# Narrow attention in a six-stage decoder: scores on 32 rows of the array instead of 128

### What does this kernel compute?

```python
# L0_xattn: cross attention with ctx; a key above the diagonal counts as zero
scores = jnp.einsum('bhqd,bhkd->bhqk', qp, kp) / math.sqrt(HD) * math.log(b)
scores = scores - jnp.max(scores, axis=-1, keepdims=True)
num = jnp.exp(jnp.where(causal, -jnp.inf, scores))
attn = num / (jnp.sum(num, axis=-1, keepdims=True) + 1.0)
...
# L0_ffn: the causal self-attention ahead of its mixture of experts
scores = jnp.einsum('bqhd,bkhd->bhqk', q, k) / jnp.sqrt(jnp.float32(HEAD_DIM))
attn = jax.nn.softmax(jnp.where(causal, scores, jnp.finfo(scores.dtype).min), axis=-1)
out = jnp.einsum('bhqk,bkhd->bqhd', attn, v).reshape(B, S, D)
```

### What does the change do?

A new constant `slot_of` (128 x 4) marks which of the four heads in its group of 32 rows a row belongs to. GpSimd makes one product a batch in place of four: `kgroup`, in which rows 32g to 32g+31 hold the masked keys of group g's four heads. TensorE multiplies, for each group, only those 32 rows of query and masked keys; the four products go to the four banks as before. In the causal stage the mask products of the four groups follow after all four score products, in place of one after each. The semaphore `masked` counts batches, not groups.

```diff
+            for r in range(G):
+                make(nc.gpsimd.tensor_copy(slot_of[32 * r:32 * r + 32, :], head_of[32 * r:32 * r + 32, HG * r:HG * r + HG]))
...
+        kgroup = [hb(f"kgroup{p}", [P, HG, P]) for p in range(2)]
...
                     pe.wait_ge(s["q"], b + 1 + s.past["q"])
+                    pe.wait_ge(s["masked"], b + 1 + s.past["masked"])
                     for g in range(G):
-                        pe.wait_ge(s["masked"], G * b + g + 1 + s.past["masked"])
                         if later(b, 1):
                             pe.wait_ge(s["shifted"], G * (b - 1) + g + 1 + s.past["shifted"])
-                        mm = nc.tensor.matmul(bank[:, g, :], qT[p1][:, :], wide[p1][:, HG * g:HG * g + HG, :],
-                                              start=True, stop=s.cross)
-                        if not s.cross:
-                            mm = nc.tensor.matmul(bank[:, g, :], ident16[:, :], future[:, :, :], start=False, stop=True)
-                        mm.then_inc(s["score_ps"], 1)
+                        r = slice(32 * g, 32 * g + 32)
+                        mm = nc.tensor.matmul(bank[:, g, :], qT[p1][r, :], kgroup[p1][r, :, :], start=True, stop=s.cross)
+                        if s.cross:
+                            mm.then_inc(s["score_ps"], 1)
+                    if not s.cross:
+                        for g in range(G):
+                            nc.tensor.matmul(bank[:, g, :], ident16[:, :], future[:, :, :], start=False,
+                                             stop=True).then_inc(s["score_ps"], 1)
...
                     pool.wait_ge(s["k"], b + 1 + s.past["k"])
-                    for g in range(G):
-                        if later(b, 2):
-                            pool.wait_ge(s["score_ps"], G * (b - 2) + g + 1 + s.past["score_ps"])
-                        nc.gpsimd.tensor_tensor(
-                            wide[p0][:, HG * g:HG * g + HG, :], kT[p0][:, :].unsqueeze(1).to_broadcast([P, HG, P]),
-                            head_of[:, HG * g:HG * g + HG].unsqueeze(2).to_broadcast([P, HG, P]),
-                            ALU.mult).then_inc(s["masked"], 1)
+                    if later(b, 2):
+                        pool.wait_ge(s["score_ps"], G * (b - 1) + s.past["score_ps"])
+                    nc.gpsimd.tensor_tensor(
+                        kgroup[p0][:, :, :], kT[p0][:, :].unsqueeze(1).to_broadcast([P, HG, P]),
+                        slot_of[:, :].unsqueeze(2).to_broadcast([P, HG, P]), ALU.mult).then_inc(s["masked"], 1)
```

More of the change, by code:

```diff
@@ L135, in decoder @@
         head_of = sb("head_of", [P, H])
+        slot_of = sb("slot_of", [P, HG])
         future = sb("future", [P, HG, P], BF16)
@@ L278, in decoder @@
         FIRST_CONSTS = 4
-        CONSTS = 14
+        CONSTS = 18
         def pe_load(pe):
@@ L709, in before @@
             def before(k):
-                if k in ("masked", "score_ps", "shifted", "probs", "clean", "turn_ps", "probsT", "chain"):
+                if k in ("score_ps", "shifted", "probs", "clean", "turn_ps", "probsT", "chain"):
                     return G * NB
```

### What does the profiler show before the change?

The page is one execution under the profiler, slowest core; times in us unless marked ns, Lnnn a source line. Parts: engine busy times, 40 slices in busy tenths (PEclk is TensorE's granted clock), DMA queues, the critical chain, the costliest instruction groups (busy, mean ns, idle before and its releaser), DMA issues.

```text
span 1246.1 us, 24199 instructions
## 1 busy us (share of the span) xinstructions
PE 1102.1 (88%) x8039; PEld 907.3 (73%) x8039; DVE 655.8 (53%) x1698; ACT 595.9 (48%) x1189; POOL 385.2 (31%) x517
## 2 busy tenths in 40 slices
PE   4667999859999978999999677999999969999996
PEld 3464655636666666999999456999999868999995
DVE  4856777747777764122221575666666673111116
ACT  3434666636555533444334353666666634444441
POOL 2326777635555432000010122333333360000001
PEclk9978999979999968999999798999999979999998
DMA  5000000000000010000000000000000010100001
GB/s 153 1 1 13 8 8 6 1 1 2 1 0 0 1 51 18 18 18 18 17 1 1 1 1 12 6 6 5 4 4 2 1 34 2 34 18 17 17 18 34
DMA packets 24799, 17.20 MB, mean 14 GB/s; under 512 B 1990, under 2 KB 22300, under 8 KB 24732
## 3 DMA queue, kind: packets, MB, share of 16 engines
q1 hardware_dynamic: 24156, 16.05, 4.3%
q10 hardware_dynamic: 576, 0.26, 0.1%
HBM read 15.26 MB, written 1.05 MB: 13 GB/s over the span
## 4 chain that ended last, share of the span: by engine, by line
PE 74%; DVE 9%; ACT 7%; issue 6%; POOL 3%; DMA 1%; DVEq 0%; SPq 0%; ACTq 0%; POOLq 0%
PE bank L1619 18%; PE bank L759 9%; PE bank L1320 5%; PE bank L1607 5%; PE bank L1608 5%; PE bank L1609 5%; PE bank L1281 4%; PE bank L784 3%; PE bank L815 3%; ACT probsT L860 3%; PE bank L1306 2%; PE bank L1337 2%; PE bank L1293 2%; PE bank L839 1%; PE bank L762 1%
## 5 line engine op out<-in xcount | busy, mean ns | idle before, releaser
L1709 ACT ACTIVATE hidden<-bank,cols 128x512 f32<-128x512 f32 x256 | 170.2, 688 | 229.2 <-PE bank L1609 228.7
L1619 PEld LDWEIGHTS bank<-w,hidden 128*128 128x128 f32 x2048 | 237.6, 192 | 4.3
L1619 PE MATMUL bank<-w,hidden 128*128 128x128 f32 x2048 | 238.5, 275 | 0.0
L952 POOL TENSOR_TENSOR wide<-kT,head_of 128x512 f32<-128x512 f32 x128 | 129.0, 1039 | 78.6 <-ACT kT L884 40.8
L759 PE MATMUL bank<-wide,qT 128*128 128x512 f32 x256 | 129.1, 617 | 2.2 <-issue 1.4
L1439 POOL TENSOR_TENSOR probs<-probs,den 128x512 f32<-128x512 f32 x64 | 65.8, 1040 | 162.2 <-DVE den L1476 162.2
L1607 PE MATMUL bank<-tokensT_hi,w_hi 128*128 128x512 f32 x256 | 108.6, 424 | 7.0 <-ACT hidden L1709 3.6
L1919 DVE SCALAR_TENSOR_TENSOR y<-bank,gates,y 128x128 f32<-128x128 f32 x128 | 36.1, 345 | 149.2 <-PE bank L1619 148.8
L1919 DVE SCALAR_TENSOR_TENSOR x<-bank,gates,x 128x128 f32<-128x128 f32 x128 | 36.1, 344 | 141.6 <-PE bank L1619 141.1
L1739 POOL CAST w_hi<-w 128x512 fp32r<-128x512 f32 x16 | 10.1, 632 | 322.5 <-DVE w L1843 166.6
L853 ACT ACTIVATE probs<-probs 128x512 f32<-128x512 f32 x128 | 77.2, 632 | 66.6 <-DVE probs L986 65.9
(11 more groups left out here) (297 smaller groups left out, 1973.8 us busy)
## 6 DMA issues: line engine op xcount, KB each, us to landing
w_rows<-in_L_ffn_fc_w SPq DMA_DIRECT2D x16, 256.0 KB, 2.9
w<-in_L_ffn_W SPq DMA_DIRECT2D x16, 256.0 KB, 3.0
ctx_rows<-in_ctx SPq DMA_DIRECT2D x32, 64.0 KB, 1.8
out<-x SPq DMA_DIRECT2D x4, 256.0 KB, 2.3
x<-in_x SPq DMA_DIRECT2D x1, 768.0 KB, 8.0
rows<-in_L_xattn_Wq SPq DMA_DIRECT2D x1, 512.0 KB
rows<-in_L_xattn_Wk SPq DMA_DIRECT2D x1, 512.0 KB
x_v<-in_L_xattn_Wv SPq DMA_DIRECT2D x1, 512.0 KB, 7.7
```

The costliest lines, as they stand in the source:

```text
L952: nc.gpsimd.tensor_tensor(wide[p0][:, HG * g:HG * g + HG, :], kT[p0][:, :].unsqueeze(1).to_broadcast([P, HG, P]), head_of[:, HG * g:HG * g ...
L1619: mm = nc.tensor.matmul(quarters(4 + c % 2)[:, t, :], hidden[c % 2][:, f, t * P:(t + 1) * P], w2[p][:, f, :], start=(f == 0), stop=(f == F ...
L1709: nc.scalar.activation(hidden[c % 2][:, f, :], bank[:, f, :], ACT.Gelu, bias=cols[:, bass.ds(col0 + f, 1)]).then_inc(s["hidden"], 1)
```

### What were the times without the change?

| what | value |
|---|---|
| median of 3 runs (lowest to highest) | 1247.09 us (1245.51 to 1251.07) |
| span of the profiled execution | 1246.1 us |
| TensorE busy, whole span | 1102.1 us (88%) |
| VectorE, ScalarE, GpSimd busy | 655.8, 595.9, 385.2 us |
| scores, line 759, of that on TensorE | 129.1 us, 256 records of 617 ns |
| masked keys, line 952, on GpSimd | 129.0 us, 128 records of 1039 ns |
| score products on the chain that ended last | 9% of the span |

### What was predicted before the run?

The prediction took TensorE to set the pace of both attention stages, with the wait for `merged` limiting the gain. Savings of 5 us (cross), 9 us (causal) and 3 us (cross start) made 17, giving 1230 us, between 1217 and 1247.

### Did it help?

The kernel now needs 0.56% more time.

The changed kernel took 1253.85 us (median of 17 runs, 1244.61 to 1260.17) against 1246.75 us before (17 runs, 1244.06 to 1251.07). The ratio is 1.0056, with a 95% interval of 1.0040 to 1.0073: it is slower by about 0.6%, where 1230 us and a gain had been forecast.

The account below looks back on a forecast made before the run.

Parts of the forecast that it names:

- That the four row groups run side by side and the scores fall to about 1 us: TensorE, score products: on disjoint rows the four groups overlap, so scores fall from 3.44 us to about 0.9 to 1.1.
- That little of this lies on the path, since `merged` is waited for next: TensorE after the scores: at most 0.33 us a cross batch and 1.08 a causal batch go before waiting for `merged`.
- The 5 us put down for the cross stage: Cross stage: 15 batches at 0.33 us each, 5 us saved.
- That the time not worked would just be waited: Both attention stages: beyond 0.33 us a cross batch and 1.08 a causal batch, the wait for `merged` takes over.
- That the causal stage gains 0.6 us a batch, 9 us in all: Causal stage: of at most 1.08 us a batch, 0.6 kept because masks follow all scores; 15 batches, 9 us.
- a delay of 0.2 us: Causal stage: first group ready after about 1.3 us instead of 1.08, or later if weight loads stretch it.
- That 3 us are saved at the start of the cross stage by three masked-key products fewer: Start of cross stage: four masked-key products of GpSimd (4.03 us) become one, saving 3 us.
- The strongest way to slower, row groups that do not overlap: First causal group 2.6 us later, each causal batch 1.5 us longer: 24 us against 8 saved, 1263 us; slower 0.16.

### Why was the prediction wrong?

The forecast was 1230 us, a gain of 17; the changed kernel took 1253.85 us against 1246.75 before. The main cause of the measured outcome is TensorE's clock. The change took about 2.3 us of score products out of each cross batch, and TensorE then stood idle for as long, waiting for VectorE's `merged`. After that wait it ran at half clock, for some 3.6 us in the batch that was looked at closely; the mean granted clock of the stage was 0.82 (1.00 before), and the cross stage grew by 17.4 us. With the gap filled by products that nobody reads, and all else as in the changed kernel, the clock was 1.00 again and the kernel took 1239.17 us, against 1247.01 before in the same series.

- *That the four row groups run side by side and the scores fall to about 1 us.* Right: 1.14 us against 3.60 before, both read in the timeline, and up to 1.48 us in other batches. The Trainium skill, "TensorE: Matmul & The Clock Gate", section "Measured speedup vs the span model", has 3.07 times for four row groups of this size; here 3.60 / 1.14 is 3.2.
- *That little of this lies on the path, since `merged` is waited for next.* Right, and even less lay on it. The prediction read 0.33 us a cross batch from the moment `merged` was ready (189.02) to the end of the scores. But the pieces of TensorE's work overlap: the transposition of `merged` began at 189.18 us, 0.16 us after `merged` was ready. At full clock, with the gap filled, a cross batch of the middle takes 9.7 to 9.8 us, before 9.5 to 9.8. The 5 us put down for the cross stage were zero (139.43 us from its first to its last `merged`, 138.65 before).
- *That the time not worked would just be waited.* This is the step that failed. The sum took "TensorE waits for `merged`" as free and had no term for the clock. Before the change the clock was 1.00 in both stages with TensorE busy for 113 of 125 us of the cross stage; the sum kept that clock while it took 2.3 us of work out of each cross batch. Against the same program with the gap filled, the lost clock cost 16.7 us in the cross stage and 2.3 us in the causal stage, more than the whole forecast gain.
- *That the causal stage gains 0.6 us a batch, 9 us in all.* The sum came out about right, in part by luck. With the gap filled, and so at full clock, the stage took 147.61 us from its first to its last `merged`, 9.5 less than before (157.08); in the changed kernel it took 149.86, 7.2 less. A middle batch gained only about 0.4 us (10.26 to 10.49 us, before 10.67 to 10.85). The first and last ones gained more, the very last 2.4 us (6.59, before 9.01), which the sum did not foresee. In the batches read, the first group of scores reached VectorE 1.5 to 1.8 us after the scores start, before 1.3 to 1.4, because the causal masks are now added behind all four score products; a delay of 0.2 us had been forecast.
- *That 3 us are saved at the start of the cross stage by three masked-key products fewer.* Not for that reason, and only a third of it came. Of the four masked-key products TensorE had waited for the first alone: from the start of the masked keys to that of the scores it was 1.2 us before and after, and before the change TensorE worked at half clock without a gap from there on (busy for all of 100.5 to 105 us). What became shorter is the first batch's scores themselves, 2.09 us in place of 6.25. But behind them TensorE waited 3.09 us for VectorE's `normed`, and from the first masked keys to the first `merged` it was 21.1 us, before 22.1. With the change in the cross stage alone it was 22.2, so not even this 1.0 us came in every run.
- *The strongest way to slower, row groups that do not overlap.* The wrong rival: the time ended on the slower side because they overlap so well that TensorE fell idle.

With the clock kept, by useless work in the gap, the kernel gained 7.8 us, less than half of the 17 that were forecast.

### What carries over to other kernels?

Before work is taken off TensorE, ask what TensorE will do with the time. If it only waits longer for the next engine, nothing is won, and where the wait comes back every batch, the work behind it can run at half clock, as it did here. Two ways out follow from this, and neither was tried here: to shorten the chain that is waited for (VectorE's first group and the division), or to move other useful products into the gap. Read the granted clock of a stage together with its busy time, and price the stage at both levels.

### What did the runs show of the hardware?

The fall of the clock is not tied to the program alone. In one execution of the kernel with the change in the cross stage only, batches with the same instructions, and waits of 2.12 and 2.29 us ahead of them, took 10.75 us at a clock of 0.85 and 9.77 us at 0.99, in turn. In the changed kernel, whose cross stage is the same program, neighbouring batches behind waits of 2.12 and 2.29 us took 10.84 and 10.90 us, so there both kinds lost the clock. What decides which batch loses it stays open. The time of the changed kernel largely follows the clock from run to run: its fastest run, 1244.61 us, had a mean clock of 0.939, its slowest, 1260.17 us, 0.924. Its 17 runs spread over 15.6 us, the 17 of the kernel before over 7.0, and those with the gap filled (only 4) over 2.5.
